# A two-layer graph network: reloading an operand earlier, filling part of it in place, and starting twelve products of the second layer inside the first

**Profile.** How to read it: one execution, slowest core, us unless ns; L and a number is a source line. 1 busy time by engine, 2 the same in 40 slices (tenths; PEclk the granted TensorE clock), 3 DMA queues, 4 the chain that set the end, 5 groups by cost and what they waited for, 6 DMA issues and landing times.

```text
span 1070.3 us, 38440 instructions
## 1 busy us (share of the span) xinstructions
PE 942.5 (88%) x14592; PEld 880.3 (82%) x14592; DVE 696.6 (65%) x2388; ACT 534.1 (50%) x1143; POOL 756.2 (71%) x757
## 2 busy tenths in 40 slices
PE   1599899989899798998979987989899989999994
PEld 0499888978799687888878877989889989999994
DVE  8868776876778767887677782355455545554334
ACT  7456565655566555765656661353245525533200
POOL 8367767777777777777777671777767767767671
PEclk9999999999999989999999977999999999999998
DMA  9467777877788758877877777767656856676772
GB/s 306 158 214 248 256 252 240 264 259 233 244 283 277 255 169 268 285 241 255 261 220 230 242 243 241 238 172 218 177 157 171 236 157 168 170 222 168 206 217 60
DMA packets 141368, 237.75 MB, mean 222 GB/s; under 512 B 20050, under 2 KB 101308, under 8 KB 138620
## 3 DMA queue, kind: packets, MB, share of 16 engines
q1 hardware_dynamic: 80832, 144.35, 41.2%
q0 software_dynamic: 35584, 72.92, 25.1%
q10 hardware_dynamic: 24764, 17.95, 5.4%
HBM read 182.71 MB, written 52.43 MB: 220 GB/s over the span
## 4 chain that ended last, share of the span: by engine, by line
PE 45%; POOL 8%; issue 6%; DVE 4%; DMA 3%; ACT 3%; ACTq 2%; SPq 1%; DVEq 0%; POOLq 0%
PE ps_dense L1341 16%; PE ps_count L1341 11%; POOL rows L577 8%; PE ps_count L1329 6%; PE ps_win L1280 6%; PE ps_self L1399 3%; DMA rows<-x_parts_rows,idx 2%; ACT counts L1127 2%; PE ps_node L1412 2%; DMA h_parts<-h_parts_rows 1%; DVE h_rest L926 1%; SPq L498 1%; ACTq L1102 1%; PE ps_win L1287 1%; PE ps_count L1333 1%
## 5 line engine op out<-in xcount | busy, mean ns | idle before, releaser
L1127 ACT CAST counts<-ps_count 128x294 f32 x992 | 456.8, 502 | 346.0 <-PE ps_count L1329 207.4
L577 POOL DMA_INDIRECT rows<-x_parts_rows,idx x442 | 446.8, 1011 | 158.1 <-issue 125.0
L1341 PE MATMUL ps_dense<-counts,h_parts 128*128 128x136 bf16 x5292 | 450.3, 226 | 11.4 <-DVE sums L825 7.2
L1341 PEld LDWEIGHTS ps_dense<-counts,h_parts 128*128 128x128 bf16 x5292 | 350.6, 99 | 44.8 <-issue 9.2
L577 POOL DMA_INDIRECT rows<-h_parts_rows,idx x286 | 279.3, 977 | 127.6 <-issue 86.0
L1329 PE MATMUL ps_count<-is_code,is_lane 128*128 128x294 bf16 x992 | 285.5, 312 | 31.9 <-ACT counts L1127 27.2
L1280 PE MATMUL ps_win<-onehot,feats 128*128 128x40 f32 (+1 forms) x1564 | 253.4, 241 | 33.7 <-DMA rows<-x_parts_rows,idx 13.3
L1280 PEld LDWEIGHTS ps_win<-onehot,feats 128*128 128x128 f32 (+1 forms) x1564 | 212.7, 163 | 40.1 <-issue 25.5
L790 DVE TENSOR_SCALAR is_lane<-column,lane 128x128 bf16<-128x128 bf16 x496 | 138.4, 279 | 99.9 <-PE ps_count L1333 91.4
L792 DVE TENSOR_SCALAR is_code<-codes,code 128x637 bf16<-128x637 f16 x496 | 198.6, 400 | 0.0
L1280 PE MATMUL ps_win<-onehot,rows 128*128 128x40 bf16 (+1 forms) x2224 | 150.4, 187 | 2.3 <-DVE sums L803 2.3
(11 more groups left out here) (99 smaller groups left out, 790.6 us busy)
## 6 DMA issues: line engine op xcount, KB each, us to landing
feats<-in_edges_dram SPq DMA_DIRECT2D x196, 256.0 KB
counts_kept<-counts SPq DMA_DIRECT2D x20, 1764.0 KB
counts<-counts_kept SPq DMA_DIRECT2D x140, 252.0 KB
rows<-x_parts_rows,idx POOLq DMA_INDIRECT x442
x_parts_rows<-h_parts SPq DMA_DIRECT2D x7, 672.0 KB, 8.0
h_parts<-h_parts_rows SPq DMA_DIRECT2D x7, 672.0 KB, 8.7
h_parts_rows<-row_parts ACTq DMA_DIRECT2D x16, 288.0 KB
rows<-h_parts_rows,idx POOLq DMA_INDIRECT x286
```

What stands on the lines that cost most here:

```text
L577: nc.gpsimd.indirect_dma_start(rows[:, SUB * slot + c, :], None, table[:, :], bass.IndirectOffsetOnAxis(ap=indices[:, c:c + 1], axis=0)).t ...
L1127: nc.scalar.copy(counts[:, buffer_of(j), :, at(offset + first, count)], ps_count[:, COUNT_BANK[q], 0:count * TILES].rearrange("p (r t) -> ...
L1341: last = nc.tensor.matmul(bank, h_parts[:, t, k, :], counts[:, b, t, 0:WIDE], start=(t == 0 and k == 0), stop=(t == TILES - 1 and k == PAR ...
```

**Old kernel.**

- time, median of 3: 1075.0 us (1073.76 to 1080.83)
- span of the profiled execution: 1070.3 us
- TensorE busy: 942.5 us (88%)
- VectorE busy: 696.6 us (65%)
- ScalarE busy: 534.1 us (50%)
- GpSimd busy: 756.2 us (71%)

**Reference program.**

```python
def _layer(h, edge_feats, src, dst, deg, iso, Wn, Ws, Wi, num_nodes):
    msg = (h[src] + edge_feats) @ Wn.T
    agg = segment_sum(msg, dst, num_segments=num_nodes)
    agg = agg / maximum(deg, 1.0)[:, None]
    self_msg = where(iso[:, None], h @ Wi.T, h @ Ws.T)
    x = agg + self_msg
    return where(x >= 0, x, SLOPE * x)

h = _layer(x, edge_attr, src, dst, deg, iso, Wn0, Ws0, Wi0, 6250)
h = _layer(h, edge_attr, src, dst, deg, iso, Wn1, Ws1, Wi1, 6250)
out = layernorm(x + h)          # x is 6250 x 128, 100000 edges sorted by dst, float32
```

**Modification.**

1. The seven reloads of `h_parts` are issued at fixed beats: three of them 2, 4 and 6 beats after the last dense product of layer 0, four in beats 192 to 195, where they were all issued at the end of layer 0's program of SyncE. The last reload is cut to the tiles that precede trio 15.
2. Trios 15 and 16 write their three parts straight into `h_parts` and store from there, with a semaphore of their own. All their stages fall in one beat each (`FAST`), where they were spread over up to five.
3. TensorE multiplies twelve of layer 1's pieces (cuts 0 to 5 of the first two groups) before layer 1: two, three, three and two in the beats around trio 15, two after the last trio's products. They were all at the start of layer 1.
4. ScalarE waits for the stores of the turned features later and piecewise.

```diff
+    EARLY = 2 * (CUTS - 1)
+    FIRST_EARLY = READY[0][-2]
+    EARLY_AT = {FIRST_EARLY - 1: 2, FIRST_EARLY: 3, FIRST_EARLY + 1: 3, FIRST_EARLY + 2: 2}
+    DIRECT = TRIOS - 2
+    FIRST_DIRECT = 3 * DIRECT - 1
...
-    FAST = {"inputs": 0, "degrees": 1, "invert": 1, "products": 2, "activate": 2, "parts": 3, "last_part": 3,
-            "turn": 3, "keep": 3, "keep_turned": 4}
+    FAST = {name: 0 for name in SLOW}
...
+        def own_tiles(u):
+
+            if u < DIRECT:
+                return row_parts[:, 0:real(u), :, :]
+            return h_parts[:, 3 * u - 1:3 * u - 1 + real(u), :, :]
...
                 sp.wait_ge(group_multiplied, len(USED))
-                sp.wait_ge(parts_stored, 16 * min(-(-r.stop // TRIO), TRIOS))
-                sp.dma_start(h_parts[:, CUT * i:CUT * (i + 1), :, :].rearrange("p t k d -> p t (k d)"),
+                if i == CUTS - 1:
+                    r = slice(r.start, P + P * FIRST_DIRECT)
+                sp.wait_ge(parts_stored, 16 * -(-r.stop // TRIO))
+                sp.dma_start(h_parts[:, r.start // P - 1:r.stop // P - 1, :, :].rearrange("p t k d -> p t (k d)"),
                              by_tile(h_parts_rows[r, :])).then_inc(parts_loaded[i], 16)
...
-                cuts = list(range(CUTS))
+                load_beat = {LAST_MULTIPLY + 2 + 2 * i: i for i in range(3)}
+                load_beat.update({WINDOWS - 7 + i: i for i in range(3, CUTS)})
...
-                    if k == max(LAST_MULTIPLY + 2, WINDOWS - FEATS):
+                    if k == WINDOWS - FEATS:
                         for l in range(CUTS):
                             load_counts(l)
-                    while cuts and k > max(LAST_MULTIPLY + 2, WINDOWS - FEATS) and (
-                            READY[0][min(-(-P * (1 + CUT * (cuts[0] + 1)) // TRIO), TRIOS) - 1] + 7 <= k):
-                        load_parts(cuts.pop(0))
-                for i in cuts:
-                    load_parts(i)
+                    if k in load_beat:
+                        if k + FEATS >= WINDOWS:
+                            sp.wait_ge(window_summed, min(k, WINDOWS) - 1)
+                        load_parts(load_beat[k])
...
-                    pool.wait_ge(parts_stored, 16 * TRIOS)
+                    pool.wait_ge(parts_stored, 16 * DIRECT)
+                    pool.wait_ge(last_parts_stored, 16 * (TRIOS - DIRECT))
...
+            def last_trio(u):
+
+                node_inputs(0, u)
+                invert(u)
+                activate(0, u)
+                cut_h(u)
+                dve.wait_ge(group_multiplied, len(USED))
+                last_part(u, own_tiles(u))
+
             def node_stage0(beat):
 
-                if (0, "last_part", beat) in STAGE and (0, "parts", beat) not in STAGE:
-                    last_part(STAGE[0, "last_part", beat])
+                if STAGE.get((0, "inputs", beat), 0) >= DIRECT:
+                    last_trio(STAGE[0, "inputs", beat])
+                    return
...
             def keep_h(u):
 
                 c = slice(0, real(u) * D)
+                to = own_tiles(u)
                 act.wait_ge(x_taken, u + 1)
-                if u:
-
-                    act.wait_ge(parts_stored, 16 * u)
-                nc.scalar.copy(row_parts[:, 0:real(u), 0, :], by_row(upper(h_diff[:, c]))).then_inc(part_copied, 1)
+                if u < DIRECT:
+                    if u:
+                        act.wait_ge(parts_stored, 16 * u)
+                nc.scalar.copy(to[:, :, 0, :], by_row(upper(h_diff[:, c]))).then_inc(part_copied, 1)
...
                     pe.wait_ge(parts_loaded[cut], 16)
+                    if cut == CUTS - 1:
+                        pe.wait_ge(part_copied, 2 * TRIOS)
+                        pe.wait_ge(last_part_made, TRIOS)
...
             def layer0():
+                early = 0
                 for k in range(BEATS[0]):
...
+                    if k == WINDOWS:
+                        for s in range(early, EARLY):
+                            multiply_piece(s)
...
+                    for s in range(early, early + EARLY_AT.get(k, 0)):
+                        multiply_piece(s)
+                    early += EARLY_AT.get(k, 0)
                     node_late(k)
...
+                    if k == 0:
+                        s = EARLY
```

More of the change, by code:

```diff
@@ L188, in gnn_resnorm_kernel @@
         READY[1].append(max(beat, READY[1][-1] + 3) if u else beat)
+    EARLY = 2 * (CUTS - 1)
[3 more added lines that the diff above has]
+    FIRST_DIRECT = 3 * DIRECT - 1
+    assert sum(EARLY_AT.values()) + 2 == EARLY and FIRST_DIRECT >= CUT * (CUTS - 1)
     SLOW = {"inputs": 0, "degrees": 1, "invert": 2, "products": 3, "activate": 4, "parts": 5, "last_part": 6,
             "turn": 5, "keep": 6, "keep_turned": 7}
-    FAST = {"inputs": 0, "degrees": 1, "invert": 1, "products": 2, "activate": 2, "parts": 3, "last_part": 3,
-            "turn": 3, "keep": 3, "keep_turned": 4}
+    FAST = {name: 0 for name in SLOW}
     STAGE = {(0, name, READY[0][u] + (FAST if u >= TRIOS - 2 else SLOW)[name]): u
@@ L352, in gnn_resnorm_kernel @@
         parts_stored = sem("parts_stored")
+        last_parts_stored = sem("last_parts_stored")
         h_turned = sem("h_turned")
@@ L518, in _ @@
             with sp.If(flag == 0):
-                cuts = list(range(CUTS))
+                load_beat = {LAST_MULTIPLY + 2 + 2 * i: i for i in range(3)}
+                load_beat.update({WINDOWS - 7 + i: i for i in range(3, CUTS)})
+                assert sorted(load_beat.values()) == list(range(CUTS)) and max(load_beat) < BEATS[0]
                 for k in range(BEATS[0]):
@@ L888, in cut_h, with last_part @@
                                         ALU.subtract).then_inc(h_rest_made, 1)
-            def last_part(u):
+            def last_part(u, to):
                 c = slice(0, real(u) * D)
                 dve.wait_ge(h_rest_made, u + 1)
-                if u:
-                    dve.wait_ge(parts_stored, 16 * u)
-                nc.vector.tensor_tensor(row_parts[:, 0:real(u), 2, :], by_row(h_rest[:, c]),
+                if u < DIRECT:
+                    if u:
+                        dve.wait_ge(parts_stored, 16 * u)
+                nc.vector.tensor_tensor(to[:, :, 2, :], by_row(h_rest[:, c]),
                                         by_row(upper(h_rest[:, c])), ALU.subtract).then_inc(last_part_made, 1)
@@ L927, in normalize @@
                                             ALU.subtract, ALU.mult).then_inc(y_made, 1)
-            def node_stage0(beat):
-                if (0, "last_part", beat) in STAGE and (0, "parts", beat) not in STAGE:
-                    last_part(STAGE[0, "last_part", beat])
+            def last_trio(u):
[5 more added lines that the diff above has]
+                last_part(u, own_tiles(u))
+            def node_stage0(beat):
+                if STAGE.get((0, "inputs", beat), 0) >= DIRECT:
+                    last_trio(STAGE[0, "inputs", beat])
+                    return
+                if (0, "last_part", beat) in STAGE:
+                    u = STAGE[0, "last_part", beat]
+                    last_part(u, row_parts[:, 0:real(u), :, :])
                 if (0, "invert", beat) in STAGE:
@@ L938, in node_stage0 @@
                     cut_h(STAGE[0, "parts", beat])
-                    if (0, "last_part", beat) in STAGE:
-                        last_part(STAGE[0, "last_part", beat])
                 if (0, "inputs", beat) in STAGE:
@@ L1029, in node_trio @@
                     cut_h(u)
-                    last_part(u)
+                    if u >= DIRECT:
+                        dve.wait_ge(parts_stored, 16 * DIRECT)
+                    last_part(u, own_tiles(u))
                 else:
@@ L1143, in keep_h @@
                 c = slice(0, real(u) * D)
+                to = own_tiles(u)
                 act.wait_ge(x_taken, u + 1)
-                if u:
-                    act.wait_ge(parts_stored, 16 * u)
-                nc.scalar.copy(row_parts[:, 0:real(u), 0, :], by_row(upper(h_diff[:, c]))).then_inc(part_copied, 1)
+                if u < DIRECT:
+                    if u:
+                        act.wait_ge(parts_stored, 16 * u)
+                nc.scalar.copy(to[:, :, 0, :], by_row(upper(h_diff[:, c]))).then_inc(part_copied, 1)
                 act.wait_ge(h_rest_made, u + 1)
-                nc.scalar.copy(row_parts[:, 0:real(u), 1, :], by_row(upper(h_rest[:, c]))).then_inc(part_copied, 1)
+                nc.scalar.copy(to[:, :, 1, :], by_row(upper(h_rest[:, c]))).then_inc(part_copied, 1)
                 act.wait_ge(part_copied, 2 * (u + 1))
                 act.wait_ge(last_part_made, u + 1)
+                stored = parts_stored if u < DIRECT else last_parts_stored
                 act.dma_start(by_tile(h_parts_rows[trio_cols(u), :]),
-                              row_parts[:, 0:real(u), :, :].rearrange("p t k d -> p t (k d)")).then_inc(parts_stored, 16)
+                              to.rearrange("p t k d -> p t (k d)")).then_inc(stored, 16)
```

(6 more changed lines are left out.)

**Outcome.** Slower: a run takes 1.4% more time than it did.

| | before | after |
|---|---|---|
| time, median | 1077.3 us (1073.76 to 1080.83, 4 runs) | 1091.49 us (1088.79 to 1097.24, 4 runs) |
| ratio to before | 1 | 1.0143, 95% interval 1.0102 to 1.0185 |
| span of the profiled execution | 1070.3 us | 1095.4 us |

The median before is of four runs, one more than the three given ahead of the prediction. The change costs about 14 us. The two profiled executions differ by more, 25.1 us, because the one lies at the low end of its kernel's runs and the other is the longest of its four. So the stage that was changed is measured by itself: from the issue of layer 1's first counts loads (beat 191 in both) to the first window of layer 1.

A forecast was written before the change was run, and what follows sets the result against it. With four pieces left behind the last trio, its store and gathers were to bound the passage between the layers. The sum 12.4 + 3 - 3 - 9.7 gave about 3 us slower: 1077 us, range 1067 to 1088.

The forecast's parts named there:

- about 3 us slower: Between the layers: 12.4 us of pieces plus 3 at lower clock, less 3 in waits, less 9.7 won; 1077 us predicted.
- TensorE's idle time moves from the reloads to the gathers and the counts of the first early piece: Between the layers: 2.6 us of reload waits go; TensorE waits instead for gathers and for counts loaded just before use.
- 18.5 us in place of 28.2, 9.7 won: Layer 0's last window to layer 1's first: 6.5 us node work, 5 store, 4 gathers 1.25 apart, some 2 to landing.
- Ten pieces ahead cost 12.4 us at full clock, 3 more at the lower clock, and 3 fall into waits: Before the last trio: ten pieces at 1.24 us each, up to twice that at clock 0.50; some 3 us fill TensorE's waits.
- The strongest other side, 1064 us: Between the layers: full clock sooner and early gathers remove 7 us of waits and 5 of low clock; over 1% faster, 0.1.
- The range, 1067 to 1088: Whole kernel: range around the predicted 1077 us, with chance 0.72 of a time within 1% of the kernel before.

**Why the prediction was wrong.**

The main cause of the 14 us: twelve dense products of layer 1 were moved in front of the last trio's store. They bring two waits of 5.6 and 6.2 us for their own operands there, and leave too little work behind to cover the store and the gathers, a wait of 10.3 us, where the kernel before had 2.6 us of waits for reloads. With all else of the change kept and no piece ahead the kernel took 1075.59 us, a ratio of 0.9992 to the kernel before, against 1.0143 with them. With both operand waits shortened and the wait for the store left out, twelve pieces ahead gave 0.9996.

- *The direction, about 3 us slower, and the mechanism "TensorE's idle time moves from the reloads to the gathers and the counts of the first early piece"*: right in direction; of this mechanism the counts were given no time, and the reloads' wait came back larger instead of going. The change does not remove work from TensorE; it moves it from a place where it covered a latency.
- *From layer 0's last window to layer 1's first 18.5 us in place of 28.2, 9.7 won*: 19.2 us measured, 8.9 won. The forecast was 6.5 us of node work, 5 of store, and 7 for four gathers and their landing; measured were 6.3, 6.5 and 6.5. The store was to be quick because the reloads were out of its way. They were, though not where the forecast put them: the DMA share was 0.14 from 650 to 658 us, and the first of the last four was issued at 658.13. With no piece ahead the first gather did start 2.75 us after the store's issue; with twelve ahead seven counts loads, set free by them, were issued beside it.
- *Ten pieces ahead cost 12.4 us at full clock, 3 more at the lower clock, and 3 fall into waits: 12.4 in all*: this is the step that failed. The stretch from the counts loads to the last window grew by 23.3 us, and waits for the pieces' operands, which the sum left out, are most of what it lacks:

```profile
634.88:650.35 15.47, 13.67 (x147) 12.95 (x146) 9.41 (x30) 3.52 (x8) 5.74 (x6) 0.62 0.55 184
639.60:678.33 38.73, 26.41 (x352) 25.21 (x350) 9.28 (x29) 3.68 (x8) 5.05 (x5) 0.76 0.55 179
```

  These are the stretch before and after: length, busy us of TensorE, its weight loads, VectorE, ScalarE and GpSimd, then granted clock, DMA share and GB/s. TensorE's busy time grew by 12.7 us and its idle time by 10.5. The 12.7 are close to the forecast's 12.4, but not for its reasons: the ten pieces took about 17 us, because four of them ran at the lower clock right behind the two waits (42 matmuls in 4.51 and in 5.06 us, where 42 took 2.49 later), 4.6 us over the full clock and not 3; the other work of the stretch took some 4 us less, in a stretch with a mean clock of 0.76 in place of 0.62; and the stretch before had 1.8 us of idle time to fill, not 3. That these cancel is luck. Missing were the operands. Counts: named in words, but given no number. They had been issued at beat 191 for use behind the last trio, 21 us later; used in beat 191, the first landed 7.99 us after its issue. Reloads: the forecast took 2.6 us of waits as removed, where one of 6.2 us came in their place, since four reloads are issued behind the last trio's x load, and that waits for trio 15. With both loads issued sooner the ratio fell from 1.0143 to 1.0054, 9.6 us, close to what the sum lacks (14.2 less 3, about 11 us).
- *The strongest other side, 1064 us, by a clock that is back to full sooner*: did not come. TensorE stood idle in three places, the four pieces behind the first two ran at about half speed, and from 690 to 697 us, where it ran no matmul at all, the mean granted clock was 0.68.
- *The range, 1067 to 1088*: its top was 3.5 us too low, by the same missing waits.

The Trainium skill says on the page "DMA: Bandwidth & Descriptors", section "Anatomy of one DMA — SWDGE (gpsimd) path", that DMA engines do not wait on semaphores: the wait is on the issuing sequencer, before dispatch. The trace agrees for SyncE: the first of the last four reloads (cut 3), which needed only the first ten trios in DRAM, was issued at 658.13, 0.49 us after the x load (657.64) that had waited for trio 15, and with the reloads placed in front of that load TensorE's wait of 6.2 us was gone.

**What to carry to other kernels.**

Before moving work to fill a gap, ask what it was covering where it stood: here independent products behind the last producer hid a store and its gathers, 13 us with seven loads issued beside the store and by estimate some 9 without (2.75 us to the first gather, and 6.5 from there), and the pieces moved away showed again as idle time. Ask also what the moved work sets free: multiplied early, the pieces let the next loads go just when the store was on the path. Work that is moved ahead needs its operands ahead too; list for each moved instruction the issue time of every load it waits for, and the waits that stand before that issue in the same engine's program. And split the stage at one event (here the last window added): the gain behind it (8.9 us) was forecast well, the loss before it (23.3) at little more than half.

**What was not expected of the hardware.**

- TensorE's clock fell in the long wait and was not back at once behind it. Windows of the kernel after, around its 10.3 us wait (engines' busy us (instructions) PE, PEld, DVE, ACT, POOL; granted clock, DMA share, GB/s):

```profile
680.00:690.00 10.00, 6.93 (x98) 6.55 (x98) 4.18 (x14) 2.24 (x5) 0.00 (x0) 1.00 0.60 190
690.00:700.00 10.00, 2.43 (x28) 2.22 (x29) 0.99 (x4) 0.88 (x2) 6.78 (x8) 0.62 0.46 144
700.00:710.00 10.00, 9.76 (x141) 8.81 (x139) 4.81 (x17) 4.41 (x11) 7.56 (x9) 0.86 0.63 169
```

  The kernel before had a granted clock of 1.00 in all three. Means of 0.62 and 0.86 say that part of each stretch stood at the lower level, 1.2 GHz. The first window's 12 matmuls took 0.56 us, where they took 0.46 before. What this adds to the time was not measured by itself.
- The same transfer landed much later where others were issued beside it. The last trio's store of 192 KB landed 2.0 us after its issue with no piece ahead (DMA share 0.49 between 661 and 665 us) and 5.7 us in the kernel after (0.86 between 683 and 691 us). A reload of 672 KB, issued in the kernel after behind a stretch with a share of 0.32 (655 to 660 us), landed after 5.36 us; one of the kernel before, issued at 657.95 in a row of seven (1.09 between 655 and 660 us), after 9.24 us. The first counts load, 252 KB, landed after 7.99 us, in a stretch (640 to 650 us) with a share of 1.03 and 353 GB/s, where six more counts loads, edge loads and reloads had been issued.
